# Attention and quantised layer on eight cores: first queries from float32 matmuls on whole own rows, the end's quantising steps in halves of 128 columns, new orders

**Profile.** One profiled execution on the slowest core, in us unless ns is written; L12 is line 12 of the kernel. 1 busy time (PEld: TensorE's weight loads), 2 busy tenths in 40 slices (PEclk: granted clock), 3 DMA queues, 4 the chain that ended last, 5 costly groups with the idle time before them and its releaser, 6 DMA issues.

```text
span 272.7 us, 5246 instructions; the slowest of 8 cores (270.7 to 272.7 us)
## 1 busy us (share of the span) xinstructions
PE 263.2 (97%) x1430; PEld 224.9 (82%) x1430; DVE 214.4 (79%) x436; ACT 169.6 (62%) x329; POOL 74.1 (27%) x84
## 2 busy tenths in 40 slices
PE   7899999999999999999999999999999999999992
PEld 7899987888887888888888888878888788899981
DVE  2388989789997883797988388899879997549674
ACT  3359954897649764636756445947639988755300
POOL 1765648396660000000022200000000553643100
PEclk9999999999999999999999999999999999999996
DMA  5959723022200000000032100000000227900001
GB/s 133 292 148 236 220 53 64 1 27 74 71 8 0 1 0 4 0 2 2 9 50 62 59 1 1 3 0 0 4 0 2 77 54 145 247 24 0 2 0 40
DMA packets 10036, 14.43 MB, mean 53 GB/s; under 512 B 3596, under 2 KB 5004, under 8 KB 9880
## 3 DMA queue, kind: packets, MB, share of 16 engines
q1 hardware_dynamic: 10008, 14.11, 20.5%
HBM read 13.80 MB, written 0.30 MB: 52 GB/s over the span
## 4 chain that ended last, share of the span: by engine, by line
PE 84%; DVE 8%; issue 4%; DMA 1%; ACT 1%; DVEq 0%; ACTq 0%
PE score L663 36%; PE product L663 32%; PE shared L663 8%; PE score L723 3%; DVE logits L1180 2%; PE shared L754 1%; DVE parts L1186 1%; DMA y<-x_own 1%; PE max_rows L763 1%; DVE largest L1166 1%; PE product L692 1%; PE product L885 1%; DVE score L1158 1%; PE shared L692 1%; DVE uc_lo L1056 1%
## 5 line engine op out<-in xcount | busy, mean ns | idle before, releaser
L663 PE MATMUL product<-parts,h_parts 128*128 128x512 f32 (+1 forms) x420 | 96.9, 381 | 0.5 <-DVE parts L1186 0.4
L663 PE MATMUL score<-uc_hi,ht_parts 128*128 128x512 f32 (+1 forms) x304 | 95.5, 379 | 0.1
L663 PEld LDWEIGHTS product<-parts,h_parts 128*128 128x128 f32 x420 | 75.9, 188 | 15.8 <-issue 1.2
L973 ACT ACTIVATE logits<-score 128x512 f32<-128x512 f32 x72 | 40.9, 571 | 43.9 <-DVE largest L1166 28.7
L663 PEld LDWEIGHTS score<-uc_hi,ht_parts 128*128 128x128 f32 x304 | 56.1, 188 | 12.3 <-issue 2.6
L663 PE MATMUL score<-uc_lo,ht_parts 128*128 128x512 f32 (+1 forms) x152 | 56.7, 373 | 0.0
L1166 DVE TENSOR_TENSOR largest<-score,largest 128x512 f32<-128x512 f32 (+1 forms) x64 | 41.9, 655 | 16.3 <-PE score L663 13.2
L1186 DVE TENSOR_TENSOR parts<-logits,parts 128x512 fp32r<-128x512 f32 x72 | 48.7, 693 | 6.0 <-ACT parts L985 5.8
L978 ACT ACTIVATE logits<-logits 128x512 f32<-128x512 f32 x72 | 42.4, 603 | 10.4 <-DVE logits L1180 10.3
L985 ACT ACTIVATE parts<-logits 128x512 fp32r<-128x512 f32 x72 | 42.1, 602 | 6.7 <-PE product L663 5.6
L1180 DVE TENSOR_TENSOR logits<-logits,max_rows 128x512 f32<-128x512 f32 x72 | 45.2, 649 | 1.1 <-PE max_rows L763 1.1
(11 more groups left out here) (167 smaller groups left out, 311.4 us busy)
## 6 DMA issues: line engine op xcount, KB each, us to landing
logits<-w_q SPq DMA_DIRECT2D x8, 256.0 KB, 4.9
logits<-w_k SPq DMA_DIRECT2D x8, 256.0 KB, 5.2
logits<-x SPq DMA_DIRECT2D x4, 512.0 KB, 7.3
raw<-w_v SPq DMA_DIRECT2D x8, 256.0 KB, 4.1
raw<-w_o SPq DMA_DIRECT2D x8, 256.0 KB, 4.4
logits<-inverse_rows SPq DMA_DIRECT2D x1, 1536.0 KB, 12.5
base<-w_v_last SPq DMA_DIRECT2D x8, 128.0 KB, 3.8
y<-x_own SPq DMA_DIRECT2D x1, 256.0 KB, 3.3
```

The source lines that it names most:

```text
L663: mm = pe.matmul(dst, lhs[a], rhs[b], start=start and i == 0, stop=stop and i == 2)
L973: act.activation(logit_cols(v, f)[:, 0:w], score_bank(v, f)[:, 0:w], ACT.Copy).then_inc(copied, 1)
```

**Old kernel.**

- median of 3 runs: 273.65 us
- profiled execution: 274.19 us
- its span, slowest core: 272.7 us (the cores: 270.7 to 272.7)
- PE busy: 263.2 us, 97% of the span
- DVE busy: 214.4 us, 79%
- ACT busy: 169.6 us, 62%
- POOL busy: 74.1 us, 27%
- chain that ended last: PE 84%, DVE 8%, issue 4%, DMA 1%, ACT 1%
- granted TensorE clock, cores: 0.991 to 0.997

**Task.**

```python
# query (1, 2048, 256); w_q, w_k, w_v (256, 2048); w_o (2048, 256); ffn_weight (256, 256)
def attn(x):
    q, k, v = ((x @ w + b).reshape(1, 2048, 16, 128) for w, b in ((w_q, b_q), (w_k, b_k), (w_v, b_v)))
    logits = einsum('bthd,bThd->bhtT', q, k) * rsqrt(128)
    logits = logits - 1e10 * (1 - (i >= j))            # causal
    return einsum('bhtT,bThd->bthd', softmax(logits), v).reshape(1, 2048, 2048) @ w_o + b_o

def quant_dequant(a):                                  # blocks of 128 elements
    s = max(abs(block)) / 448
    return float32(float8_e4m3fn(block / s)) * s

def ffn(x):
    return quant_dequant(x) @ quant_dequant(ffn_weight).T

x = query + attn(layernorm(query))
x = x + ffn(layernorm(x))
```

**Patch.** The first pair of heads (k = 0) no longer uses split operands for its queries: ScalarE writes the turned own rows whole into a float32 buffer of its own (step O, ahead of step o, into the room of `largest`), and TensorE makes the queries in four float32 matmuls from them and the weight tile as it was loaded. So tile 0 is not split any more, step o's two parts are first needed by pair 1, and the first semaphore wait of the splits moves to tile 1. Tile 0's staging slot, which tile 7 is loaded into, comes free with the queries of pair 0 and not with its split.

At the end the steps from the maximum to the rounding are made for the two blocks of 128 columns in turn, each block with a semaphore of its own, where they were made on 256 columns at once; the two steps of the rounding, joined before, are steps of their own (9 steps become 10), and a transpose of a block waits for that block alone.

The orders of all four engines are new. At the start of TensorE's, 10 of the unread transposes stand ahead of step o and 8 behind it, where it was 2 and 16. At its end the 24 unread transposes stand between the product of the first tile and the transposes of the second, where they stood ahead of the product; ScalarE copies the first tile's turned blocks ahead of the second tile's deviation, where it was behind it. The middle lines of the orders are left out below.

```diff
@@ -97,7 +97,7 @@
 TILE_NO = {t: n for n, t in enumerate(TILES)}
 
 WHOLE = (0,1,3,5,7)
-SPLIT = [(n,) for n, (kind, k) in enumerate(TILES) if kind == "q" or k not in WHOLE]
+SPLIT = [(n,) for n, (kind, k) in enumerate(TILES) if n > 0 and (kind == "q" or k not in WHOLE)]
 LATE = [("v", k) for k in range(PAIRS)] + [("o", k) for k in range(PAIRS)]
 LATE_NO = {t: n for n, t in enumerate(LATE)}
 LATE_HI_ON = "PPPPAAAAAAAAAAAA"
@@ -116,12 +116,13 @@
 PROJECTED_NO = {s: n for n, s in enumerate(PROJECTED)}
 
 FP8_STEPS = 8
-ROW_STEPS = 9
+ROW_STEPS = 10
+WHOLE_STEPS = 3
 ROOT_STEPS = 5
 
 PE_KINDS = {"i": [(k,) for k in range(len(WARM_MORE))], "o": [()], "q": ALL_PAIRS, "u": KEYED, "x": ALL_GROUPS, "S": ALL_FILLS, "t": ALL_UNITS,
             "m": ALL_UNITS, "V": ALL_FILLS, "r": TURNED, "b": TURNED, "a": ALL_PAIRS, "p": PROJECTED, "w": [()], "z": ROW_TILES, "f": ROW_TILES}
-ACT_KINDS = {"d": [(k,) for k in range(NORMS)], "G": HI_ON_ACT, "X": LATE_HI_ON_ACT, "h": NORM_ON_ACT, "o": [()], "q": SPLIT_PAIRS, "u": KEYED,
+ACT_KINDS = {"d": [(k,) for k in range(NORMS)], "G": HI_ON_ACT, "X": LATE_HI_ON_ACT, "h": NORM_ON_ACT, "O": [()], "o": [()], "q": SPLIT_PAIRS, "u": KEYED,
              "x": ALL_GROUPS, "C": ALL_FILLS, "E": ALL_FILLS, "H": ALL_FILLS, "s": TURNED, "c": EXTRACTED, "b": TURNED,
              "a": ALL_PAIRS, "w": [()], "D": ROW_TILES, "z": ROW_TILES, "k": [()], "j": [()]}
 DVE_KINDS = {"n": [(k,) for k in range(GROUPS + 1)], "l": [(k,) for k in range(NORMS)], "o": [()], "q": ALL_PAIRS, "u": KEYED, "x": ALL_GROUPS,
@@ -131,18 +132,18 @@
              "R": [(r, k) for r in range(HALVES) for k in range(ROOT_STEPS)], "f": ROW_TILES}
 POOL_KINDS = {"W": SPLIT, "g": NORM_ON_POOL, "h": [(g,) for g in range(GROUPS)], "b": [()], "v": ALL_PAIRS, "X": [(n,) for n in range(len(LATE))], "A": LOW_ON_POOL}
 
-PE_ORDER = ("ioiiqquuquuquuquuquuxquuquuxuuxxSSSSSSSSSStSmxSSxSSxSSxSVStSVmSSSVVSVVVVtSSSSVmVSSVSVVSSVSSVSVVVtSSS"
...
-            "rabaaaaaappppppppppppppppzifzf")
-ACT_ORDER = ("dGoGGGuuqGuuudGuqGuuhuuxGdqGuuhuuxuuxxCCCCdCCCjChCCxChCxECHCExCCEEEHCHEEHCCHHCEHCEEHECCHEECHccHEExCH"
...
-DVE_ORDER = ("nloqquunquuqluuquuqnuulquuqxuuxuYuxxMMnMMnMMMMltMMBMBxMBMxMMBBxMLMBMLBMtBeLBMLBBLBeMLBBLMBMMLLLBcMtc"
...
-             "aaAaAaAaAaAaAwaAAyZZZZRZZZZRRRZRyZZZZZZRZRZRZRRff")
-POOL_ORDER = ("WWWWWWWWWWWhbvhXhvhvXvXvXvvvXXXXXXXXXXXX")
+PE_ORDER = ("iioiqquuquuquuquuquuxqxuuquuuuxxSSSSSSSSSStSmxSSxSSxSSSxVStSVSVSmSSVSVtVVVSSSVmSVSVSSSSSVVVVSVtVmVSS"
...
+            "rabaaaapappapppppppppppppzfizf")
+ACT_ORDER = ("dGOoGGuuquGuuduGqGuuhuxuGdqGuuhuuxuuxxCCCCCdCCChCCxChCxCjECxCHCEHCECHECEHCEHHEHCCEHCCEEEEHEcCcEHCCHE"
...
+DVE_ORDER = ("nloqquuqnuuquulquuqnuulquuqxuuxuuxYxMMnMMnMMMMletMMMBxMBMxMBBMMxLMBMLBtMBMLMeeBLLMMBBMBLLBBMLBBtBBBc"
...
+             "aaAaAAaaAAaaAaAwAyZZRRRZRZZRZZZZZyZZZZRZRZZRZRZZRff")
+POOL_ORDER = ("WWWWWWWWWWhbhhhvXvvXvXvvvXvXXXXXXXXXXXX")
 
 
 def in_order(kinds, order):
@@ -228,6 +229,7 @@
         x_rows = slots(x_slot, KT * DM // COLS).rearrange("p s (n d) -> p (s n) d", d=DM)
         own_t = parts[:, 0, :, :].rearrange("p s (c n) -> p s c n", c=DC)
         own_t_hi, own_t_lo = (own_t[:, i, :, :] for i in range(2))
+        own_whole = largest[:, :].rearrange("p (c n) -> p c n", c=DC)
 
         def query_head(k):
 
@@ -308,6 +310,7 @@
         x_filled = sem("x_filled")
         x_hi_done = sem("x_hi_done")
         x_read = sem("x_read")
+        own_whole_done = sem("own_whole_done")
         front_filled = sem("front_filled")
         front_hi_done = sem("front_hi_done")
         front_read = sem("front_read")
@@ -348,6 +351,7 @@
         ffn_read = sem("ffn_read")
         weight_step = sem("weight_step")
         row_step = [sem(f"row_step{r}") for r in range(HALVES)]
+        block_step = [[sem(f"block_step{r}_{b}") for b in range(DC)] for r in range(HALVES)]
         root_steps = [sem(f"root_steps{r}") for r in range(HALVES)]
         end_std_done = sem("end_std_done")
         quant_filled = sem("quant_filled")
@@ -581,7 +585,7 @@
             def tile(n):
 
                 src, both = staged[:, n % STAGED, :], tile_parts(TILES[n])
-                if n == 0:
+                if n == SPLIT[0][0]:
                     pool.wait_ge(h_done, 1)
                 if HI_ON[n] == "A":
                     pool.wait_ge(act_hi_done, sum(m <= n for m, in HI_ON_ACT))
@@ -694,10 +698,20 @@
 
             def query(k):
 
+                bank = bank_for("q", k)
+                if k == 0:
+                    pe.wait_ge(staged_loaded[0], 16)
+                    pe.wait_ge(own_whole_done, 1)
+                    w = staged[:, 0, :].rearrange("p (c n) -> p c n", c=DC)
+                    for e in range(2):
+                        for c in range(DC):
+                            mm = pe.matmul(bank[:, e * OWN:(e + 1) * OWN], w[:, c, e * P:(e + 1) * P], own_whole[:, c, :],
+                                           start=c == 0, stop=c == DC - 1)
+                    mm.then_inc(front_filled, 1)
+                    return
                 split(pe, TILE_NO["q", k])
-                if k == 0:
+                if k == 1:
                     pe.wait_ge(front_read, FRONT_NO["o",] + 1)
-                bank = bank_for("q", k)
                 w = tile_parts(("q", k)).rearrange("p s (c n) -> p s c n", c=DC)
                 for e in range(2):
                     for c in range(DC):
@@ -859,9 +873,9 @@
 
                 if r == 0:
                     pe.wait_ge(spread_read, UNITS - MOVED)
-                pe.wait_ge(row_step[r], ROW_STEPS)
                 need(pe, quant_t_done, DC * r)
                 for b in range(DC):
+                    pe.wait_ge(block_step[r][b], ROW_STEPS - WHOLE_STEPS)
                     pe.transpose(quant_bank(b), yq_rows[:, r, b * P:(b + 1) * P], ident[:, :]).then_inc(quant_filled, 1)
 
             def ffn(r):
@@ -930,6 +944,10 @@
 
                 act.wait_ge(front_filled, FRONT_NO[step] + 1)
 
+            def own_at_once():
+                filled("o")
+                act.activation(own_whole.rearrange("p c n -> p (c n)"), front_bank("o"), ACT.Copy, scale=2 * SCALE).then_inc(own_whole_done, 1)
+
             def own():
                 filled("o")
                 act.activation(own_t_hi.rearrange("p c n -> p (c n)"), front_bank("o"), ACT.Copy, scale=2 * SCALE)\
@@ -1033,7 +1051,7 @@
 
                 act.activation(unused[:, :], ident[:, 0:1], ACT.Exp)
 
-            step = {"d": deviation, "h": rows, "G": tile_hi, "X": late_hi, "s": sums, "b": spread, "o": own, "x": transposed, "q": query,
+            step = {"d": deviation, "h": rows, "G": tile_hi, "X": late_hi, "s": sums, "b": spread, "O": own_at_once, "o": own, "x": transposed, "q": query,
                     "u": keyed_query, "C": copy, "E": exponential, "H": hi, "c": weighted, "a": attended, "w": ffn_weight, "D": end_deviation,
                     "z": quantised, "k": root_table, "j": exponential_table}
             act.wait_ge(eps_done, 1)
@@ -1263,33 +1281,38 @@
             def end_rows_step(r, k):
 
 
-                need(dve, row_step[r], k)
                 stats, moments, *_ = last_norms
-                rows, magic = yq_rows[:, r, :], yq_magic[:, r, :]
-                blocks = rows.rearrange("p (b d) -> p b d", d=P)
-                largest_, inv = (scales[:, 1, i, r * DC:(r + 1) * DC] for i in (0, 2))
-                if k == 0:
-                    dve.wait_ge(attended_done, r + 1)
-                    ins = dve.bn_stats(stats[:, r, :], y[:, r, :])
-                elif k == 1:
-                    ins = dve.bn_aggr(moments[:, r, :], stats[:, r, :])
-                elif k == 2:
-                    ins = dve.tensor_scalar(rows, y[:, r, :], moments[:, r, 0:1], None, ALU.subtract)
-                elif k == 3:
-                    ins = dve.tensor_reduce(largest_, blocks, AX.X, ALU.max, apply_absolute_value=True)
-                elif k == 4:
-                    ins = dve.reciprocal(inv, largest_)
-                elif k == 5:
-                    for b in range(DC):
-                        ins = dve.tensor_scalar(blocks[:, b, :], blocks[:, b, :], inv[:, b:b + 1], FP8_MAX, ALU.mult, ALU.mult)
-                elif k == 6:
-                    ins = dve.tensor_scalar(magic.bitcast(I32), rows.bitcast(I32), EXPONENT_BITS, None, ALU.bitwise_and)
-                elif k == 7:
-                    ins = dve.tensor_scalar(magic, magic, FP8_MIN_NORMAL, ROUND_TO_4_BITS, ALU.max, ALU.mult)
-                else:
-                    link(dve.tensor_tensor(rows, rows, magic, ALU.add))
-                    ins = dve.tensor_tensor(rows, rows, magic, ALU.subtract)
-                ins.then_inc(row_step[r], 1)
+                if k < WHOLE_STEPS:
+                    need(dve, row_step[r], k)
+                    if k == 0:
+                        dve.wait_ge(attended_done, r + 1)
+                        ins = dve.bn_stats(stats[:, r, :], y[:, r, :])
+                    elif k == 1:
```

(51 more changed lines are left out.)

**After the run.** The edit cost 0.6% of the run time.

The changed kernel takes 275.24 us, the median of 4 runs (274.88 to 275.51), against 273.54 us of the kernel before on the same chip (273.31 to 273.95). The ratio is 1.006, with a 95% interval of 1.004 to 1.0079: slower by 1.7 us, where 272.3 us had been forecast. The profiled execution took 275.47 us, and the span of its slowest core is 273.9 us.

A forecast was written before the change was run, and what follows sets the result against it. TensorE, busy for 97% of the span, was taken to bound the kernel from first queries to last projection. Gains of 0.65 + 0.2 + 0.6 = 1.45 us, less 0.1 us for new orders, gave 273.65 - 1.35 = 272.3 us, range 271.5 to 273.2.

The forecast's parts named there:

- The middle's work stays the same: Between front and end: the work is unchanged; only 0.1 us of the gain is taken off for new orders.
- 0.1 us taken off for the new orders: Middle: new orders cost 0.1 us of the gain, as TensorE has next to no idle time to win, some to lose.
- the strongest way to a slower kernel: Middle: new orders open TensorE waits ahead of scores or products; two microseconds more of them would bring 274.3 us.
- slower by over 0.2%: Whole kernel: the outcome of a time more than 0.2% above the kernel before; chance 0.05.
- First queries from 10.28 to about 9.45 us: Front: with eight unread transposes fewer behind the turning, the first queries start 0.85 us sooner; 0.65 us counted after the give-back.
- the first pair's float32 matmuls giving back 0.2 us: Front: four float32 matmuls (eight records, 1.89 us) replace twelve split ones (1.68 us), giving back 0.2 us.
- 0.2 us from the quantising chain in blocks: End, VectorE: two blocks in turn fill 0.11 us gaps between dependent steps; after more instructions' fixed part, 0.2 us gained.
- 0.6 us between the last rounding and the last addition: End: the first block's transposes, copies and matmuls go ahead; VectorE's four 0.48 us additions cap the gain at about 0.6 us.

**Why the prediction was wrong.**

The kernel became slower by 1.7 us (275.24 against 273.54 us, ratio 1.006, interval 1.004 to 1.0079), and 272.3 us had been forecast. **The main cause is one collision in the new orders.** VectorE makes the causal mask, on 16 columns, just when GpSimd has begun to subtract on 1,020 columns of the sequence. GpSimd's subtraction runs from 37.89 to 40.27 us on one core, and the mask from 37.93 to 40.30 us: 2.37 us instead of 0.22. The first maximum, the copy of the first score and the bank for the fourth score follow late, and TensorE loses 1.2 us on every core (two neighbouring matmuls start 1.38 to 1.46 us apart, where 0.23 us is usual). With the mask alone moved behind the subtraction the kernel took 274.18 us, 1.06 us less, and the stretch from first score to last projection fell by 1.38 us. With the collision alone put into the old kernel that one rose from 273.57 to 274.84 us. So the collision is about two thirds of the loss.

Point by point:

- **"The middle's work stays the same", with 0.1 us taken off for the new orders.** This step failed, and it cost most. The work was the same, and the stretch from first score to last projection grew by 2.01 us, from 223.97 to 225.98 us. The mask's collision is 1.38 us of it. Another 0.67 us came off when the last unit's row maxima, which VectorE made behind two small steps on the totals, were put ahead of them: TensorE had lost 0.5 us waiting for these maxima, and with both changes the stretch was 223.93 us. The first of those steps, on 4 columns, was itself held by a subtraction of GpSimd, for 0.69 us instead of 0.15, which is as much as the wait; no run kept the order and took this meeting away, so which of the two was needed is not shown. Two profiles with the same orders in the stretch lay 0.3 us apart, so the two shares are good to a few tenths. With all orders of the middle as before, and the new front and end kept, the kernel took 272.90 us, 0.2% under the old one. The prediction gave as its reason that TensorE has next to no idle time to win there and some to lose, and priced that at 0.1 us without a row. The old orders had next to no wait left, and the new waits counted nearly in full. The prediction did name this as the strongest way to a slower kernel, with two microseconds as its size, which is what came; but that size had no working behind it, so its fit is luck, and all of "slower by over 0.2%" was given one chance in twenty. It had not gone through the new orders step by step around the places where TensorE has only three banks of lead.
- **First queries from 10.28 to about 9.45 us, with the first pair's float32 matmuls giving back 0.2 us: 0.65 us gained.** The part behind the turning (the transposes of the own rows) was right: from there to the first queries it is 1.44 us instead of 2.26. What failed is that only the eight transposes taken away behind the turning were counted, and not the eight more put ahead of it. The ten transposes ahead start when the first 28 are done, and take 1.1 us. The 28 start 0.21 us apart until, at 5.8 to 7.9 us depending on the core, they come 0.11 us apart. In the profiled execution after, the own rows were ready at 7.61 us and TensorE began to turn them at 8.43 us (means of eight cores; before 7.64 and 7.82 us). So the first queries came 0.21 us sooner and not 0.8. The float32 matmuls gave back 0.28 us up to the first key products (1.97 us instead of the 1.89 that were priced), and 0.1 us more was lost between these and the first score, which the old orders there did not lose; so the first score came 0.19 us later than before. With two transposes ahead, and the middle's old orders, the first score came at 36.34 us instead of 36.89 us, where the old kernel has 37.10 us (0.21 us of this lead is own rows that were ready sooner in that profile), and two executions took 272.28 and 272.30 us. With the mask moved and two ahead, on six cores, it came 0.35 us sooner than with the mask alone moved.
- **0.2 us from the quantising chain in blocks.** A miss in size: from the second tile's addition to the end of its rounding it is 4.95 us both before and after (means of eight cores). From the maximum on, its instructions and the gaps between them take 3.14 us before and 3.16 us after, while the time in which one of its instructions ran grew from 2.51 to 2.88 us (slowest cores): filling the gaps was paid back in full by twice as many instructions.
- **0.6 us between the last rounding and the last addition.** Right: 2.70 us before, 2.00 us after. One block's transpose and copy go ahead, and four additions on VectorE set the rest. The 2.95 us of the core that was priced from hold 0.3 us of something else: its granted clock was 0.50, the lower of the two levels, from 268 to 270 us, after TensorE had stood idle for 1.84 us, and its last four matmuls took 0.41 to 0.55 us. On the seven other cores, where they took 0.28 to 0.36 us, it was 2.66 us. In the changed kernel the unread transposes stand in that gap, TensorE idles for 0.72 us there, and the granted clock stays at 1.00 on all cores; no run tests whether the one follows from the other.

In sum: forecast -0.65 for the front, +0.1 for the middle, -0.8 for the end. Up to the last addition it was +0.19, +2.01 and -0.65 us, +1.55 us in all, of the 1.7 us measured. The prediction's range began from terms that the rows could price; the term that they could not price, the orders, had been given next to no width.

**What to carry to other kernels.**

When a change comes with new orders, walk through the few places where the bounding engine has least lead, and ask of each step ahead of its releaser what else runs at that moment: a tiny instruction on VectorE can last as long as a GpSimd instruction beside it (0.22 us became 2.37 us here, and 0.15 us became 0.69 us). Of unread work put in to keep TensorE going, count what stands ahead of the first useful step at the slower pace, on the core where the pace rises last. And where the bounding engine is busy for 97%, give the range room for new waits on the slower side, as it can lose there much more than it can win.

**What the runs showed of the hardware.**

- A VectorE step on one tensor in SBUF (the mask, 128x16, float32, `tensor_scalar`) does not share with a GpSimd `tensor_tensor` on SBUF: it takes 2.37 to 2.41 us on eight cores when it starts at the other's start, 2.16 us when it starts 0.26 us into it, and 0.22 us alone. Both end together, within 0.03 us on the core shown. The Trainium skill, "SBUF — State Buffer", section "Who interferes with whom", says that VectorE in a mode that uses both of its ports, which `tensor_scalar` can enter, and GpSimd take one pair of ports for a whole instruction, and the other fully blocks. By that rule the mask can't be done before the subtraction is, and the trace agrees: 40.30 and 40.27 us.
- The first maximum, a copy that reads PSUM, took 0.69 us in the middle of the same 1,020-column subtraction (at 38.84 us, inside 38.04 to 40.43 us, in the kernel with the mask moved), and 0.69 us with GpSimd idle. The same section of the Trainium skill has VectorE instructions with at most one SBUF input and outside those modes keep clear of GpSimd, and the trace agrees.
- A VectorE addition of two tensors in SBUF (the totals, 128x4, float32, `tensor_tensor`) took 0.69 us on all eight cores of the changed kernel, with 0.67 us of a GpSimd subtraction left when it began, and ended 0.02 us behind it. It took 0.15 us in the kernel before, where 0.08 us were left. The reciprocal behind it, with one input in SBUF, took 0.18 us inside GpSimd's next subtraction.
- At the start the unread transposes of 128 columns come 0.21 us apart and later 0.11 us apart. The moment of the step differs from core to core, from 5.8 to 7.9 us in the changed kernel's profile, and the turning that waits for these transposes started between 7.99 and 9.00 us. The row of the granted clock reads full speed over this stretch, so it is the spacing of the matmuls that shows it:

```profile
core 5: us, PE busy (x) PEld busy (x) DVE busy (x) ACT busy (x) POOL busy (x), PEclk, DMA share, GB/s
0.00:8.00 8.00, 6.07 (x31) 6.10 (x32) 2.41 (x10) 2.19 (x4) 0.82 (x9) 1.00 0.72 176
```
